# A sandwich of gated convolution and expert layer: the output projection as three products of split operands, and the last two experts taken by blocks of tokens

### What is the reference?

```python
# x: (8, 512, 256) f32
h   = layernorm(x)
z   = einsum('bth,eh->bet', h, w_in) + b_in            # 512 channels
ca, cb = causal_conv64(z[:, :256]), causal_conv64(z[:, 256:])
cat = concat([ca * sigmoid(cb), cb * sigmoid(ca)])     # the gates
x1  = x + layernorm(einsum('bet,he->bth', cat, w_out) + b_out)   # the output projection
h   = layernorm(x1)
p   = softmax over tokens of silu(h @ router_w1) @ router_w2     # 16 experts
wt, idx = top_k(p, 64)                                 # 64 tokens per expert and batch row
r   = h[idx]                                           # 512 rows per expert
y   = (silu(r @ w1) * (r @ w2)) @ w3 * wt
ffn = zeros.at[idx].add(y)                             # scatter-add over all experts
out = x1 + layernorm(ffn)
```

### What was edited?

The output projection: `w_out` is split once, during the convolution (ScalarE rounds it, VectorE subtracts). For each unit ScalarE rounds the gates in two instructions, GpSimd subtracts in two, and TensorE makes `three` products in place of each plain one. The last two experts: both go by blocks of 128 rows, eight blocks in the order of `LAST_ORDER`, where block k of the last expert comes two or more steps after block k of the one before. The squares have small buffers of their own, are shared out anew between ScalarE and VectorE, and those of the first two batch rows come inside the block loop. The queue of SyncE issues the first two loads of sums, the first two stores, and then the other two loads.

```diff
+LAST_ORDER = [(0, 0), (0, 1)] + [x for k in range(2, NK) for x in ((1, k - 2), (0, k))] + [(1, NK - 2), (1, NK - 1)]
+def _last(n):
+    s, k = LAST_ORDER[n]
+    return E - 2 + s, s, k
...
-    ACT_SQUARES = [1, 2] + [3] * (B - 2)
+    ACT_SQUARES = [2] * (B // 2) + [3] * (B // 2)
...
# SyncE
-        for k in range(NK - 1):
-            load_sums(k)
-        for b in range(2):
-            store_out(b)
-        load_sums(NK - 1)
+        load_sums(0)
+        load_sums(1)
+        store_out(0)
+        store_out(1)
+        load_sums(2)
+        load_sums(3)
         for b in range(2, B):
             store_out(b)
...
# GpSimd
+        def split_gated(u, s, k):
+            pool.wait_ge(gated_hi_ready, 2 * u + k + 1)
+            pool.tensor_tensor(gated_lo[s][:, k:CB:DB, :], gated[s][:, k:CB:DB, :], gated_hi[s][:, k:CB:DB, :].bitcast(F32),
+                               ALU.subtract).then_inc(gated_lo_ready, 1)
...
                 scalars_y(n - 2, n % 2)
+            if _on(n, 0):
+                split_gated(n, n % 2, 0)
+                split_gated(n, n % 2, 1)
+            if _on(n, 2):
...
                 scalars(1, n % 2, ST, n - 2, x1_stats, x1_rstd)
...
-        for k in range(NK):
-            add_rows(E - 2, E % 2, k, rowT[:, E - 2, :], NK * (E - 2) + k + 1)
-        add_rows(E - 1, 1, 0, rowT[:, E - 1, :], NK * (E - 1) + 1)
-        add_rows(E - 1, 1, 1, rowT[:, E - 1, :], NK * (E - 1) + 2)
-        add_rows(E - 1, 1, 2, rowT[:, E - 1, :], NK * (E - 1) + 3)
-        scalars_fin(0)
-        add_rows(E - 1, 1, 3, rowT[:, E - 1, :], NK * (E - 1) + 4)
-        for b in range(1, B):
+        for n in range(2 * NK):
+            le, ls, k = _last(n)
+            add_rows(le, ls, k, rowT[:, le, :], NK * (E - 2) + n + 1)
+            if n == 5:
+                scalars_fin(0)
+                scalars_fin(1)
+        for b in range(2, B):
             scalars_fin(b)
...
# TensorE
-                pe.wait_ge(gate_ready, 4 * u + 4)
+                pe.wait_ge(gated_lo_ready, 2 * u + 2)
...
-            for c in range(CB):
-                op = pe.matmul(ps[:, 4, i * D:(i + 1) * D], gated[s][:, c, i * P:(i + 1) * P], woutT[:, c, :],
-                               start=c == 0, stop=c == CB - 1)
+            at = slice(i * P, (i + 1) * P)
+            op = three(ps[:, 4, i * D:(i + 1) * D], [(gated_hi[s][:, c, at], gated_lo[s][:, c, at], wout_hi[:, c, :], wout_lo[:, c, :])
+                                                     for c in range(CB)])
...
-        _pairs(pe, 3, E - 1, expert)
+        expert(3, 1)
+        _pairs(pe, 4, E - 2, expert)
         last_rows(0)
-        down(E - 2, 0)
+        turn_rows(E - 1, 1)
+        down(E - 3, 1)
         last_turn(0)
-        last_rows(1)
-        last_down(0)
-        last_turn(1)
-        last_rows(2)
-        last_down(1)
-        last_turn(2)
-        last_rows(3)
-        last_down(2)
-        last_turn(3)
-        last_down(3)
+        for n in range(1, 2 * NK):
+            last_rows(n)
+            last_down(n - 1)
+            last_turn(n)
+        last_down(2 * NK - 1)
...
# ScalarE
+            if q == NCH // 2 + 2:
+                act.wait_ge(wout_centred, CB)
+                act.activation(wout_hi[:, :, :], woutT[:, :, :], ACT.Copy).then_inc(wout_hi_ready, 1)
...
+        def round_gated(u, s, k):
+            act.wait_ge(gate_ready, 4 * u + 2 * k + 2)
+            if u >= 2:
+                act.wait_ge(o_ready, u - 1)
+            act.activation(gated_hi[s][:, k:CB:DB, :], gated[s][:, k:CB:DB, :], ACT.Copy).then_inc(gated_hi_ready, 1)
...
                 norm_h(n - 3, (n - 3) % 2)
+            if _on(n, 0):
+                round_gated(n, n % 2, 0)
+                round_gated(n, n % 2, 1)
             if _on(n, -1):
                 sigmoids(n + 1, (n + 1) % 2)
...
+        for n in range(1, 2 * NK):
+            last_silu_of(n)
+            if n == 6:
+                squares(0)
+            last_weigh(n - 1)
+            last_round(n)
+            if n == 6:
+                squares(1)
+        last_weigh(2 * NK - 1)
+        for b in range(2, B):
             squares(b)
...
# VectorE
+            if q == NCH // 2 + 4:
+                dve.wait_ge(wout_hi_ready, 1)
+                dve.tensor_tensor(wout_lo[:, :, :], woutT[:, :, :], wout_hi[:, :, :].bitcast(F32), ALU.subtract).then_inc(wout_lo_ready, 1)
...
-        squares(0)
-        squares(1)
-        for b in range(2, B):
-            add_x1(b - 2)
-            squares(b)
-        add_x1(B - 2)
+        for n in range(1, 2 * NK):
+            last_hidden(n)
+            if n == 6:
+                squares(0)
+            last_split(n)
+            if n == 6:
+                squares(1)
+        add_x1(0)
+        add_x1(1)
+        squares(2)
+        for b in range(3, B):
             squares(b)
+            add_x1(b - 1)
         add_x1(B - 1)
```

More of the change, by code:

```diff
@@ L102, in sandwich_kernel @@
     first = ExitStack()
+    gates_only = ExitStack()
     def sb(name, shape, dt=F32, at=None):
@@ L208, in sandwich_kernel @@
     first.close()
+    wout_hi = sb("wout_hi", [P, CB, D], F32R, gates_only)
+    wout_lo = sb("wout_lo", [P, CB, D], F32R, gates_only)
+    gated_hi = [sb(f"gated_hi{s}", [P, CB, STOK], F32R, gates_only) for s in range(2)]
+    gated_lo = [sb(f"gated_lo{s}", [P, CB, STOK], F32R, gates_only) for s in range(2)]
+    gates_only.close()
     front.close()
@@ L230, in sandwich_kernel @@
     yrow = [sb(f"yrow{s}", [P, NK, D]) for s in range(2)]
-    ACT_SQUARES = [1, 2] + [3] * (B - 2)
[L232 to L235, removed]
+    ACT_SQUARES = [2] * (B // 2) + [3] * (B // 2)
+    DVE_SQUARES = [NT - n for n in ACT_SQUARES]
+    square_v, square_a = ([sb(f"square_{n}{s}", [P, D]) for s in range(2)] for n in "va")
     ps = ctx.enter_context(nc.psum_tensor("ps", [P, 8, T], F32))
@@ L263, in sandwich_kernel @@
     gT_ready = sem("gT_ready"); sig_ready = sem("sig_ready")
-    gate_ready = sem("gate_ready")
+    gate_ready = sem("gate_ready"); gated_hi_ready = sem("gated_hi_ready"); gated_lo_ready = sem("gated_lo_ready")
+    wout_hi_ready = sem("wout_hi_ready"); wout_lo_ready = sem("wout_lo_ready")
     o_ready = sem("o_ready"); y_out = sem("y_out"); y_squared = sem("y_squared"); y_vare = sem("y_vare"); y_rstd = sem("y_rstd")
@@ L601, in scalars_fin @@
             now = slice(b * NT, (b + 1) * NT)
-            pool.wait_ge(fin_sq_v, b + 1)
-            pool.wait_ge(fin_sq_a, b + 1)
+            pool.wait_ge(fin_sq_v, sum(DVE_SQUARES[:b + 1]))
+            pool.wait_ge(fin_sq_a, sum(ACT_SQUARES[:b + 1]))
             pool.tensor_scalar(fin_var[:, now], fin_sq[:, now], 1.0 / D, EPS, ALU.mult, ALU.add).then_inc(fin_vared, 1)
@@ L827, in _ @@
         pe.wait_ge(rw2_cleared, 1)
-        pe.wait_ge(wout_centred, CB)
+        pe.wait_ge(wout_lo_ready, 1)
         _pipeline(gate_step)
@@ L912, in down, with last_rows @@
                       down_terms(s, i)).then_inc(y_mm, 1)
[L914 to L920, removed]
+        def last_rows(n):
+            le, s, k = _last(n)
+            pe.wait_ge(rlo_ready, le + 1)
+            pe.wait_ge(w12_lo_ready, le + 1)
+            if n < 2:
+                pe.wait_ge(hid_ready, FB * (E - 2) - 1 + n)
             else:
-                pe.wait_ge(last_hid, k - 1)
+                pe.wait_ge(last_hid, n - 1)
@@ L923, in last_rows @@
             at = slice(k * P, (k + 1) * P)
[L924 to L932, removed]
+            three(ps[:, 2 + 2 * (n % 2), :], [(rT_hi[s][:, c, at], rT_lo[s][:, c, at], w1_hi[s][:, c, :], w1_lo[s][:, c, :])
+                                        for c in range(DB)]).then_inc(last_gate_mm, 1)
@@ L933, in last_turn @@
+            three(ps[:, 3 + 2 * (n % 2), :], [(rT_hi[s][:, c, at], rT_lo[s][:, c, at], w2_hi[s][:, c, :], w2_lo[s][:, c, :])
+                                        for c in range(DB)]).then_inc(last_value_mm, 1)
+        def last_turn(n):
+            pe.wait_ge(last_hid, n + 1)
+            if n == 0:
+                pe.wait_ge(rlo_ready, E)
+            elif n >= 2:
+                pe.wait_ge(last_hlo, n - 1)
             for f in range(FB):
-                op = pe.transpose(ps[:, k % 2, f * P:(f + 1) * P], hid[k % 2][:, f * P:(f + 1) * P], ident[:, :])
+                op = pe.transpose(ps[:, n % 2, f * P:(f + 1) * P], hid[n % 2][:, f * P:(f + 1) * P], ident[:, :])
@@ L935, in last_turn, with last_down @@
             op.then_inc(last_hT, 1)
[L937 to L941, removed]
+        def last_down(n):
+            le, s, k = _last(n)
+            pe.wait_ge(last_hlo, n + 1)
+            pe.wait_ge(w3_lo_ready, le + 1)
+            pe.wait_ge(yrow_ready, NK * (E - 3) + 2 + 2 * n if n < 2 else NK * (E - 2) + n - 1)
+            three(ps[:, 6 + n % 2, 0:D], down_terms(s, k)).then_inc(y_mm, 1)
@@ L1209, in _, with last_silu_of, last_round, last_weigh @@
         expert(2, 0)
[L1210 to L1215, removed]
-            else:
[L1217 to L1224, removed]
```

(86 more changed lines are left out.)

### Where does the old version spend its time?

How to read it: one execution, slowest core, us unless ns; L and a number is a source line. 1 busy time by engine, 2 the same in 40 slices (tenths; PEclk the granted TensorE clock), 3 DMA queues, 4 the chain that set the end, 5 groups by cost and what they waited for, 6 DMA issues and landing times.

```text
span 560.2 us, 11494 instructions
## 1 busy us (share of the span) xinstructions
PE 515.7 (92%) x4082; PEld 455.7 (81%) x4082; DVE 378.6 (68%) x807; ACT 300.4 (54%) x578; POOL 249.8 (45%) x247
## 2 busy tenths in 40 slices
PE   7999999999999996879999999999999999999910
PEld 6788899988999885568888998889988899889810
DVE  4988546338777896856866668666686667863265
ACT  3555555546667754524665655656556565563342
POOL 1244000002222222655086666866668666646564
PEclk9999999999999999979999999999999999999975
DMA  9416887522543447226375556755577556633689
GB/s 245 131 38 154 206 248 241 177 78 77 156 124 116 129 139 230 87 66 198 112 179 120 109 168 178 178 115 112 167 178 178 111 115 168 178 37 40 127 229 318
DMA packets 64646, 83.38 MB, mean 149 GB/s; under 512 B 9824, under 2 KB 51680, under 8 KB 63584
## 3 DMA queue, kind: packets, MB, share of 16 engines
q1 hardware_dynamic: 51648, 65.30, 37.7%
q0 software_dynamic: 12288, 16.79, 17.0%
q10 hardware_dynamic: 672, 0.79, 0.5%
HBM read 60.44 MB, written 21.36 MB: 146 GB/s over the span
## 4 chain that ended last, share of the span: by engine, by line
PE 82%; DVE 8%; DMA 3%; ACT 2%; issue 2%; POOL 2%; POOLq 0%; DVEq 0%; SPq 0%; ACTq 0%
PE ps L629 52%; PE ps L741 10%; PE ps L776 9%; PE ps L874 2%; PE ps L765 2%; PE ps L795 2%; DMA stage<-ffn_sum 2%; DVE bn L1267 1%; PE ps L803 1%; PE ps L787 1%; DMA x_region<-in_L_attn_x 1%; DVE idx L1444 1%; PE ps L639 1%; DVE zw L1442 1%; DVE zw L1447 1%
## 5 line engine op out<-in xcount | busy, mean ns | idle before, releaser
L582 POOL DMA_INDIRECT ffn_sum<-yrow,sidx x48 | 77.9, 1624 | 46.9 <-ACT yrow L1180 39.6
L629 PE MATMUL ps<-rT_hi,w_hi 128*128 128x512 f32 (+1 forms) x248 | 95.8, 386 | 1.0 <-DVE hid L1592 0.9
L629 PE MATMUL ps<-rT_lo,w_hi 128*128 128x512 f32 (+1 forms) x248 | 95.2, 384 | 0.0
L629 PE MATMUL ps<-rT_hi,w_lo 128*128 128x512 f32 (+1 forms) x248 | 95.1, 384 | 0.0
L1592 DVE TENSOR_TENSOR hid<-ps,silu 128x512 f32<-128x512 f32 x60 | 41.5, 691 | 74.3 <-PE ps L629 62.8
L629 PE MATMUL ps<-w_hi,hid_hi 128*128 128x256 f32 x256 | 73.7, 288 | 1.4 <-DVE hid_lo L1637 1.4
L629 PE MATMUL ps<-w_lo,hid_hi 128*128 128x256 f32 x256 | 72.5, 283 | 0.0
L629 PE MATMUL ps<-w_hi,hid_lo 128*128 128x256 f32 x256 | 72.5, 283 | 0.0
L574 POOL DMA_INDIRECT stage<-ffn_tokens,gidx x48 | 53.8, 1120 | 21.1 <-issue 11.0
L776 PE MATMUL ps<-woutT,zw 128*128 128x256 f32 x256 | 60.2, 380 | 0.3 <-DVE zw L1400 0.3
L1166 ACT ACTIVATE silu<-ps 128x512 f32<-128x512 f32 x60 | 35.8, 597 | 45.0 <-PE ps L629 45.0
(11 more groups left out here) (180 smaller groups left out, 1064.8 us busy)
## 6 DMA issues: line engine op xcount, KB each, us to landing
stage<-in_L_ffn_w SPq DMA_DIRECT2D x48, 512.0 KB, 5.1
x_region<-hankel_rows SPq DMA_DIRECT2D x16, 512.0 KB, 4.3
x_region<-in_L_attn_x SPq DMA_DIRECT2D x8, 512.0 KB, 4.4
x_region<-hankel_rows SPq DMA_DIRECT2D x32, 128.0 KB, 4.7
zw<-in_L_attn_x SPq DMA_DIRECT2D x16, 256.0 KB, 3.0
ffn_sum<-zeros SPq DMA_DIRECT2D x16, 256.0 KB, 2.8
ffn_tokens<-zw SPq DMA_DIRECT2D x16, 256.0 KB, 2.2
stage<-ffn_sum SPq DMA_DIRECT2D x8, 512.0 KB, 6.2
```

The source lines that it names most:

```text
L582: pool.indirect_dma_start(out=acc_dram, out_offset=bass.IndirectOffsetOnAxis(ap=numbers[:, k:k + 1], axis=0), in_=yrow[s][:, k, :], in_off ...
L629: op = pe.matmul(o, a, m, start=n == 0, stop=n == len(todo) - 1)
```

### How long did it take before?

| what | us |
| --- | --- |
| median of three runs | 561.28 |
| the profiled execution, and its span in the trace | 562.05, 560.2 |
| busy in the span: TensorE, VectorE, ScalarE, GpSimd | 515.7, 378.6, 300.4, 249.8 |
| busy in 10 us of the gate stage (150 to 160): TensorE, VectorE, ScalarE, GpSimd | 10.00, 7.80, 7.51, 2.82 |
| TensorE's last product ends | 534.65 |
| busy in the last 25.2 us (535 to 560.2): TensorE, VectorE, ScalarE, GpSimd | 0, 15.46, 8.79, 13.30 |

### Did it help?

Run time went up by 1.9%.

The kernel after takes 572.76 us (median of four runs, 572.42 to 573.05), the kernel before 561.96 us in the runs beside it: a ratio of 1.0188 with a 95% interval of 1.0161 to 1.0215. It is slower by 10.8 us, where 8 us less had been forecast.

A forecast was written before the change was run, and what follows sets the result against it. TensorE bounds the gate stage before, ScalarE after; transfers and VectorE's additions fill the end. Gains of 4.5 us (gate stage) and 3.5 us (end) sum to 8 us: 553.3 us, with 568 us the other side; faster by over 0.3% had 0.85.

The forecast's parts named there:

- TensorE bounds the gate stage before, and three products cost less than the plain ones: Gate stage: TensorE never idle; 24 products take about 2.8 us, 0.65 us less a unit, 10 us over 16 units.
- ScalarE's two roundings hold the unit near 5.85 us: Gate stage: two more 128x512 roundings of about 0.6 us each a unit make ScalarE hold the unit near 5.85 us.
- GpSimd's subtractions cost their own time, about 1.2 us each: Gate stage: two subtractions of 512 columns a unit on GpSimd, about 1.2 us each, half of 2.36 us for 1024.
- the longer path: Gate stage: the longer path into the first projection costs about 1 us, leaving 4.5 us gained in the stage.
- The way to the other side: Gate stage: rounding and subtraction enter the loop, units 6.6 us, tail gains nothing, kernel 568 us; slower had chance 0.09.
- The second-last expert by blocks costs 1.8 us of TensorE: End of the kernel: four more transposed blocks of 0.44 us each, 1.8 us lost on TensorE.
- The time behind TensorE's last product falls by 5 us: End: earlier block sums, last load not behind second store, some 6.5 MB instead of 7.6; 25.5 us becomes about 20.5.
- The two terms of this end: End: 25.5 us becoming about 20.5 after TensorE's end, and 1.8 us lost on TensorE; entered as net 3.5 us gained.

### Why was the prediction wrong?

The main cause of the measured outcome: the subtractions that make the low part of the gates were put on GpSimd, and while one of them runs, two kinds of VectorE's instructions stand still. The variance of the second norm (128x2) went from 0.17 to 1.21 us in thirteen of sixteen units, and the residual addition of one early unit from 0.88 to 2.92 us, 15.5 us in all over the gate stage. The chain of waits left TensorE for a loop through VectorE, ScalarE and GpSimd in which these instructions stand, and from the first unit's output to the sixteenth's it took 96.63 us where it had taken 89.22. With the subtractions left out, and all other work of the change kept, the kernel took 559.03 us instead of 572.76; with the subtractions made but TensorE not waiting for them until the last unit, 569.48 us and units as long as after; with only the variance moved from VectorE to GpSimd, 568.34 us.

The loss does not lie evenly over the units. From the first to the fourth output the kernel lost 3.3 us (19.23 against 15.88), and from the eleventh to the fifteenth, where VectorE also searches for the router's largest values, 3.7 us (28.63 against 24.95). In between it lost only 0.4 us (43.88 against 43.49): there the standing still took away what the cheaper products would have gained, since without the subtractions this part took 41.76 us.

The Trainium skill, "SBUF — State Buffer", section "Who interferes with whom", says that VectorE and GpSimd share a second pair of SBUF ports as an exclusive lock: a VectorE instruction with two SBUF inputs contends with a GpSimd instruction that reads SBUF, and so does one in a mode that uses both ports, which a `tensor_scalar` can enter; the loser blocks fully, while an instruction with a single SBUF input outside those modes does not contend. The traces agree: the residual addition, with two inputs in SBUF, took 2.92 us for two under the subtractions and the variance, a `tensor_scalar`, 1.2 us, while the norm's statistics stayed at 418 ns. Three of the gates (128x256, one input from PSUM) lay under a subtraction in an early unit and kept their length too: 0.48 us, against 0.47 on the average of the others. Which mode the variance runs in, no run here shows.

- **TensorE bounds the gate stage before, and three products cost less than the plain ones.** Right: about 2.8 us a unit was forecast for the 24 products, and in a unit where they ran without gaps they took 2.88 instead of 3.46.
- **ScalarE's two roundings hold the unit near 5.85 us.** The size was right as far as it went: a rounding took 0.62 us, and without GpSimd's subtractions the unit was 5.94 us. But it was not the bound that mattered, and in that kernel the chain of waits goes through TensorE and ScalarE in turn, so that ScalarE alone holds its unit is not shown.
- **GpSimd's subtractions cost their own time, about 1.2 us each.** This is the step that failed. They took 1.39 us each, and GpSimd had room for them (7 of 10 us busy). What was missing is what they do to VectorE, which had 7.80 us of 10 busy before: the sum put nothing for it, without a reason. With 1.04 us of standing still in a unit VectorE was busy for 5.67 us of it instead of 4.71, and the loop took 6.27 us. In the four last units with search steps VectorE was busy for 6.77 of 7.05 us; before, 5.80 of 6.24. The forecast took the gate stage to give 4.5 us; filling it (from the convolution's end to the first unit's output) and its units lost 8.6: 1.2, about as forecast for the longer path, and 7.4.
- **The way to the other side** named the rounding and the subtraction as part of the loop, with units of 6.6 us and 568 us. The side was right, the mechanism was not: with TensorE's wait for the subtraction removed the units stayed at 6.26 us.
- **The second-last expert by blocks costs 1.8 us of TensorE.** Right in this trace: four more transposes of 0.44 us stand in the chain, and from the last unit's output to TensorE's last product were 1.83 us more. In the traces of the four other kernels with the same blocks it was 0.8 to 1.8 us more.
- **The time behind TensorE's last product falls by 5 us.** The mechanism was half right and the size was off: 1.9 us (2.5 to 2.7 in the traces of the four other kernels with the same end). The two terms of this end were also added up wrongly: 5 less 1.8 us is 3.2, where 3.5 was entered. The data left to move was as forecast, 6.56 MB instead of 7.60, and the last load no longer waited for the second store. It waited for the last scatter-add instead. That landed 7.7 us after its issue where it had taken 4.2 before, so the last load began 9.10 us after TensorE's end instead of 6.84. That the stores and loads issued beside the scatter-add slow it is likely from the order in time, and was not tested. With the projection by plain products again and only the experts' part of the change kept, the kernel took 561.29 us, 0.9987 of before (0.9964 to 1.0009).

The convolution's end came 1.75 us later in the profiled execution. It came as late (120.18 us against 119.73) in the kernel with the projection as before, at the same lower granted clock (0.83 and 0.84 between 90 and 100 us, against 1.00 before), so it is not charged to the projection; what makes it vary was not looked into.

### What carries over to other kernels?

Moving work to an engine with idle time is not free when that engine can block another: before an instruction over a whole tile goes on GpSimd, look at which of VectorE's instructions will lie beside it in time, and whether VectorE has slack for standing still until the end of it. The sign in a trace is a tiny instruction whose length depends on its neighbour: the same 128x2 operation at 169 ns in one profile and 1.2 us in the other, ending with GpSimd's. Moving the blocked instruction away gave back only part (4.4 of the 13.7 us that leaving out the subtractions gave); in its trace the block fell in part on the next one of its kind (6.2 of 13.5 us). And what a block costs is read from the stretches where the blocked engine has no slack: in the units bounded by TensorE before, the same standing still cost only the gain.

### What did the runs show of the hardware that had not been expected?

The block goes by instruction and not by amount: an operation on two numbers per partition waited over 1 us for a subtraction on 512. It goes the other way too. A subtraction of 128x512 that met no residual addition took 1.26 to 1.30 us; in the thirteen units where the first subtraction began while VectorE's residual addition still ran, it took 1.53 to 1.55, and the second, behind it, 1.26 to 1.30 again. This is read from the order in time; no run moved the addition away.

The same products did not always run at the same clock when the gate stage fills. With the variance on GpSimd, the granted clock was 0.74 between 120 and 125 us and 0.57 between 125 and 130, so mostly at 1.2 GHz in the second window, after TensorE had been busy for 4.13 and then 2.94 of 5 us, and the first unit's 24 products took 5.50 us. In the kernel after they took 3.16 us at a clock of 1.00, though TensorE had been busy there for only 3.20 us between 120 and 125.
